# Sums of five and six steps instead of four, transposes behind the sums, packed layer remainders, fewer far steps added by VectorE

**Trace summary.** The page is one execution under the profiler, slowest core; times in us unless marked ns, Lnnn a source line. Parts: engine busy times, 40 slices in busy tenths (PEclk is TensorE's granted clock), DMA queues, the critical chain, the costliest instruction groups (busy, mean ns, idle before and its releaser), DMA issues.

```text
span 1282.6 us, 20245 instructions
## 1 busy us (share of the span) xinstructions
PE 1200.2 (94%) x5952; PEld 418.2 (33%) x5952; DVE 1004.8 (78%) x880; ACT 741.8 (58%) x5301; POOL 604.8 (47%) x646
## 2 busy tenths in 40 slices
PE   0568999999999999999999999999999999999999
PEld 0222333333343333333343333333334333333333
DVE  0299998888827899998935989899971989999970
ACT  0102986755411887988522488798821288797741
POOL 7777777777726777425125777705322720000000
PEclk9889999999999999999999999999999999999999
DMA  6122333232302323222201322312211221111000
GB/s 200 27 68 60 77 77 76 69 77 72 79 25 56 77 77 76 66 59 51 74 25 41 77 77 76 77 52 76 66 41 25 57 59 51 50 58 50 18 1 0
DMA packets 42437, 77.56 MB, mean 60 GB/s; under 512 B 14916, under 2 KB 14916, under 8 KB 42184
## 3 DMA queue, kind: packets, MB, share of 16 engines
q1 hardware_dynamic: 21840, 55.26, 14.3%
q0 software_dynamic: 20480, 21.01, 8.4%
q10 hardware_dynamic: 8, 0.01, 0.0%
HBM read 76.22 MB, written 0.01 MB: 59 GB/s over the span
## 4 chain that ended last, share of the span: by engine, by line
PE 83%; DVE 7%; issue 5%; POOL 4%; DMA 0%; ACT 0%; DVEq 0%
PE t_ps L525 33%; PE z_ps L551 18%; PE t_ps L539 16%; PE t_ps L575 6%; DVE product L448 3%; PE x_ps L502 3%; POOL near_rows L310 2%; PE t_ps L587 2%; DVE far_product L463 2%; POOL rows L314 2%; DVE zb L472 2%; PE t_ps L518 1%; PE t_ps L578 1%; PE t_ps L526 1%; PE t_ps L595 1%
## 5 line engine op out<-in xcount | busy, mean ns | idle before, releaser
L448 DVE TENSOR_TENSOR product<-t_ps,q 128x1024 f32<-128x1024 f32 x504 | 600.8, 1217 | 142.4 <-PE t_ps L526 141.1
L353 ACT ACTIVATE far_product<-far_product 128x64 f32<-128x64 f32 x2544 | 608.8, 242 | 139.7 <-DVE far_product L463 139.5
L314 POOL DMA_INDIRECT rows<-tbl,ids_sb x512 | 483.2, 944 | 389.8 <-PE x_ps L502 239.0
L525 PE MATMUL t_ps<-q,w 64*128 64x512 f32 x1008 | 521.3, 620 | 19.7 <-DVE product L448 12.3
L526 PE MATMUL t_ps<-q,w 64*128 64x512 f32 x1008 | 523.0, 622 | 0.0
L353 ACT ACTIVATION_READ_ACCUMULATOR far_product<-far_product 128x1 f32 x2544 | 478.4, 188 | 0.0
L463 DVE TENSOR_TENSOR far_product<-t_ps,near_rows 128x1024 f32<-128x1024 f32 x256 | 310.9, 1215 | 86.8 <-PE t_ps L540 86.8
L539 PE MATMUL t_ps<-wf,q 64*128 64x512 f32 x512 | 273.4, 616 | 10.7 <-DVE product L448 5.8
L540 PE MATMUL t_ps<-wf,q 64*128 64x512 f32 x512 | 274.1, 617 | 0.0
L525 PEld LDWEIGHTS t_ps<-q,w 64*128 64x128 f32 x1008 | 167.0, 187 | 315.5 <-issue 168.7
L551 PE MATMUL z_ps<-product,ones 128*32 128x512 f32 x2096 | 259.0, 599 | 0.0
(11 more groups left out here) (39 smaller groups left out, 326.8 us busy)
## 6 DMA issues: line engine op xcount, KB each, us to landing
w<-w_steps SPq DMA_DIRECT2D x68, 512.0 KB
wf<-w_far SPq DMA_DIRECT2D x64, 256.0 KB, 2.7
rows<-tbl,ids_sb POOLq DMA_INDIRECT x512, 2.4
near_rows<-tbl,ids_sb POOLq DMA_INDIRECT x128, 2.5
w_sb<-w SPq DMA_DIRECT2D x1, 1792.0 KB, 9.8
w_sb<-w SPq DMA_DIRECT2D x1, 512.0 KB, 10.3
ids_sb<-ids SPq DMA_DIRECT2D x1, 240.0 KB, 8.8
z_last<-dense_t SPq DMA_DIRECT2D x1, 128.0 KB, 9.3
```

The costliest lines, as they stand in the source:

```text
L314: nc.gpsimd.indirect_dma_start(rows[:, s, t, h * E:(h + 1) * E], None, tables[f], bass.IndirectOffsetOnAxis(idx, axis=0)).then_inc(rows_in ...
L353: last = nc.scalar.activation(products[:, j, :], products[:, j, :], ACT.Copy, accum_out=sums[:, j:j + 1])
L448: nc.vector.tensor_tensor(product[:, count % R_SLOTS, :, :], t_ps[:, SLOT_OF[c, n] % T_SLOTS, :, :], by, ALU.mult)\
L525: nc.tensor.matmul(out[:, 0, :], ws[0:64, :], x[0:64], start=True, stop=True)
```

**Old kernel.**

- time, median of 3 runs: 1283.98 us (1283.48 to 1284.29)
- the profiled execution: 1284.77 us, span 1282.6 us
- TensorE busy: 1200.2 us, 94%
- VectorE busy: 1004.8 us, 78%
- ScalarE busy: 741.8 us, 58%
- GpSimd busy: 604.8 us, 47%
- products on VectorE (L448, L463): 760 shown, 1217 and 1215 ns each
- far reductions on VectorE (L472): 97, 1208 ns each
- far additions on ScalarE (L353): 2544 pieces, 159 far steps
- chain that ended last: TensorE 83%, VectorE 7%, issue 5%, GpSimd 4%

**Reference program.**

```python
e = jnp.stack([tbl_f[ids[:, f]] for f in range(40)], axis=1)      # 2048 x 40 x 64
p, q = e[:, rowidx], e[:, colidx]                                 # 780 pairs
z = jnp.einsum('bie,fie,bif->bi', p, param, q)                    # 2048 x 780
h = jnp.concatenate([z, dense_ctx], axis=1)                       # 796
h = jnp.maximum(h @ W_top1 + b_top1, 0.0)                         # 512
h = jnp.maximum(h @ W_top2 + b_top2, 0.0)                         # 256
y = h @ W_top3                                                    # 1
```

**Patch.** Sums are made for groups of 6, 5, 5, 6, 5, 5 near steps, 25 sums per chunk instead of 33, with 10 product buffers instead of 8. A transpose is moved to the next place of a sum where its tile is not needed within the 8 steps after it; the gather has 4 slots instead of 6, and 6 tiles of the next chunk instead of 8 are turned ahead. VectorE adds every sixth far step (`b % 6 == 3`) instead of every fourth, beside the early ones that it added before. The last block of the first layer's input (12 sums and 16 dense rows) is copied by DMA to four bands of 32 partitions, and its four matmuls come first, each on a band of its own. The last layer multiplies four tiles of 128 rows into four column groups. SBUF for all this comes from reusing `h1`.

```diff
-    return (k <= 8 if c == 0 else b < 7) or t == 3
+    return (k <= 8 if c == 0 else b < 7) or b % 6 == 3
...
-G_SLOTS, W_SLOTS, F_SLOTS, T_SLOTS, R_SLOTS, B_SLOTS = 6, 4, 3, 3, 8, 3
-TWICE = 8
+G_SLOTS, W_SLOTS, F_SLOTS, T_SLOTS, R_SLOTS, B_SLOTS = 4, 4, 3, 3, 10, 3
+TWICE = 6
...
-GROUPS = [(first, min(first + GROUP, NR)) for first in range(0, NR, GROUP)]
+GROUPS, _first = [], 0
+while _first < NR:
+    for _size in (6, 5, 5, 6, 5, 5):
+        if _first < NR:
+            GROUPS.append((_first, min(_first + _size, NR)))
+            _first += _size
...
+def _transposes():
+    at = {}
+    for c in range(CHUNKS):
+        if c == 0:
+            first = [k * (k - 1) // 2 + k // 4 for k in range(KP)]
+            wanted = [(0, 0, 0), (0, 0, 1)] + [(first[k] + max(0, k - 2), 0, k + 1) for k in range(1, 9)]
+            wanted += [(42 + 8 * (k - 10), 0, k) for k in range(10, KP)]
+        else:
+            wanted = [(1 + 4 * (k - TWICE) if k < 13 else 32 + 8 * (k - 13), c, k) for k in range(TWICE, KP)]
+        if c + 1 < CHUNKS:
+            wanted += [(126 + 8 * k if c == 0 else 100 + 10 * k, c + 1, k) for k in range(TWICE)]
+        ends = sorted(due(c, end - 1) for _, end in GROUPS)
+        for n, tc, tk in wanted:
+            free = [e for e in ends if e >= n and (c, e) not in at]
+            needed = NEAR_AT[tc][min(r for r in range(NR) if tk in STEPS[r])] if tc == c else NS
+            if (c > 0 or n >= 42) and free[0] <= needed - 8:
+                n = free[0]
+            at.setdefault((c, n), []).append((tc, tk))
+    return at
...
+            def pack(c):
+                sp.wait_ge(z_ready, (c + 1) * NZ)
+                for m in range(H1 // P):
+                    for grp in range(3):
+                        to = 32 * m + grp * LAST_ROWS // 3
+                        sp.dma_start(z_pack[to:to + LAST_ROWS // 3, c, :],
+                                     z_last[32 * grp:32 * grp + LAST_ROWS // 3, :]).then_inc(packed, 16)
...
+                    if c > 0 and n == 2:
+                        pack(c - 1)
...
+            pack(CHUNKS - 1)
...
             def layer1(c):
...
+                pe.wait_ge(packed, 16 * 3 * (H1 // P) * (c + 1))
+                wait_slot(PIECE_SLOT[c, 0])
+                wait_slot(PIECE_SLOT[c, 2])
                 for m in range(H1 // P):
-                    if m % 2 == 0:
-                        wait_slot(PIECE_SLOT[c, m])
+                    rows_used = slice(32 * m, 32 * m + LAST_ROWS + DENSE)
+                    nc.tensor.matmul(piece_bank(c, m), w1_sb[rows_used, NZALL - 1, m * P:(m + 1) * P],
+                                     z_pack[rows_used, c, :], start=True, stop=False)
+                for m in range(H1 // P):
                     for j in range(NZALL - 1):
...
             def layer3(c):
...
-                    last = nc.tensor.matmul(piece_bank(c, PIECES - 1)[0:1, :], w3_sb[:, j:j + 1], h2[:, j, :],
-                                            start=(j == 0), stop=(j == H2 // P - 1))
+                    for t in range(ROWT):
+                        last = nc.tensor.matmul(piece_bank(c, PIECES - 1)[32 * t:32 * t + 32, 0:P], w3_sb[:, j, :],
+                                                h2[:, j, t * P:(t + 1) * P], start=(j == 0), stop=(j == H2 // P - 1))
```

More of the change, by code:

```diff
@@ L69 @@
         SCALAR_ADDED[_c, _b] = SCALAR_ADDED.get(_last, 0) + (not _v)
-GROUP, LAG, FAR_LAG = 4, 2, 2
+LAG, FAR_LAG = 2, 2
 ZT = 64
@@ L74 @@
 LAST_Z = 2 * NR // ZT * ZT
+LAST_ROWS = 2 * (2 * NR - LAST_Z)
 NZF = NB // ROWT * 2 * NF // P
@@ L108, in due @@
     return NEAR_AT[c][r] + 1 + LAG
-GROUPS = [(first, min(first + GROUP, NR)) for first in range(0, NR, GROUP)]
+GROUPS, _first = [], 0
[4 more added lines that the diff above has]
+            _first += _size
 def q_place(c, k):
     return c % 2 * TWICE + k if k < TWICE else TWICE + k
-def transposes_before(c, n):
[L120 to L133, removed]
+def _transposes():
[17 more added lines that the diff above has]
+    return at
+TURNED = _transposes()
+def transposes_before(c, n):
+    return TURNED.get((c, n), [])
 SLOT_OF, TURN_SLOT, PIECE_SLOT, FREED = {}, {}, {}, []
@@ L193, in build @@
         z = sb("z", [P, NZALL - 1, B])
-        z_last = sb("z_last", [P, CHUNKS, B])
+        z_pack = sb("z_pack", [P, CHUNKS, B])
         w1_sb = sb("w1_sb", [P, NZALL, H1])
         w2_sb = sb("w2_sb", [P, H1 // P, H2])
-        w3_sb = sb("w3_sb", [P, H2 // P])
+        w3_sb = sb("w3_sb", [P, H2 // P, 32])
         b1_sb = sb("b1_sb", [P, H1 // P])
@@ L202, in build @@
         h2 = z[:, 0:H2 // P, :]
-        y_sb = h1[0:1, 0, :]
+        y_sb = h1[:, 0, 0:P]
+        z_last = h1[:, H1 // P - 1, :]
         t_ps = ctx.enter_context(nc.psum_tensor("t_ps", [P, T_SLOTS, 2, B], f32))
@@ L211, in build @@
         dense_in = sem("dense_in")
+        packed = sem("packed")
         y_out = sem("y_out")
@@ L267, in _ @@
             sp.dma_start(ids_sb[:, ROWT:, :], by_row[:, ROWT:, :]).then_inc(more_ids_in, 16)
-            sp.dma_start(z_last[96:96 + DENSE, :, :], dense_t.rearrange("d (c b) -> d c b", b=B))\
-              .then_inc(dense_in, 16)
+            for m in range(H1 // P):
+                sp.dma_start(z_pack[32 * m + LAST_ROWS:32 * m + LAST_ROWS + DENSE, :, :],
+                             dense_t.rearrange("d (c b) -> d c b", b=B)).then_inc(dense_in, 16)
             sp.dma_start(w1_sb[:], w1).then_inc(layers_in, 16)
@@ L361, in keep_z @@
                 else:
-                    nc.scalar.copy(z_last[0:96, c, :], z_ps[0:96, :]).then_inc(z_ready, 1)
+                    nc.scalar.copy(z_last[0:96, :], z_ps[0:96, :]).then_inc(z_ready, 1)
             def keep_far(c):
@@ L379, in store @@
                 act.wait_ge(layer_ps, (c + 1) * PIECES)
-                nc.scalar.copy(y_sb, piece_bank(c, PIECES - 1)[0:1, :]).then_inc(layer_sb, 1)
+                nc.scalar.copy(y_sb, piece_bank(c, PIECES - 1)[:, 0:P]).then_inc(layer_sb, 1)
                 act.wait_ge(layer_sb, (c + 1) * PIECES)
-                act.dma_start(y[:, c * B:(c + 1) * B], y_sb).then_inc(y_out, 16)
+                act.dma_start(y[:, c * B:(c + 1) * B].rearrange("o (t b) -> (o t) b", b=P), y_sb[0:P:32, :])\
+                   .then_inc(y_out, 16)
             def first_layer(c):
@@ L567, in layer1 @@
                 pe.wait_ge(layers_in, 80)
-                pe.wait_ge(dense_in, 16)
+                pe.wait_ge(dense_in, 16 * (H1 // P))
                 pe.wait_ge(z_ready, (c + 1) * NZ)
                 pe.wait_ge(far_ready, c + 1)
+                pe.wait_ge(packed, 16 * 3 * (H1 // P) * (c + 1))
+                wait_slot(PIECE_SLOT[c, 0])
+                wait_slot(PIECE_SLOT[c, 2])
                 for m in range(H1 // P):
-                    if m % 2 == 0:
-                        wait_slot(PIECE_SLOT[c, m])
+                    rows_used = slice(32 * m, 32 * m + LAST_ROWS + DENSE)
+                    nc.tensor.matmul(piece_bank(c, m), w1_sb[rows_used, NZALL - 1, m * P:(m + 1) * P],
+                                     z_pack[rows_used, c, :], start=True, stop=False)
+                for m in range(H1 // P):
                     for j in range(NZALL - 1):
[L575 to L579, removed]
+                        last = nc.tensor.matmul(piece_bank(c, m), w1_sb[:, j, m * P:(m + 1) * P], z[:, j, :],
+                                                start=False, stop=(j == NZALL - 2))
+                    last.then_inc(layer_ps, 1)
             def layer2(c):
@@ L639 @@
     w1 = np.zeros((NZALL * P, H1), a["W_top1"].dtype)
-    def w1_block(block):
-        return block if block < NZ - 1 else NZALL - 1
+    last = np.zeros((32, H1), w1.dtype)
+    last[LAST_ROWS:LAST_ROWS + DENSE] = a["W_top1"][FIELDS * (FIELDS - 1) // 2:]
     for r, (k, m) in enumerate(STEPS):
@@ L651 @@
                 blk, grp, s = z_place(2 * r + h)
-                w1[w1_block(blk) * P + 32 * grp + 2 * s + half] = a["W_top1"][pair]
+                if blk < NZ - 1:
+                    w1[blk * P + 32 * grp + 2 * s + half] = a["W_top1"][pair]
+                else:
+                    last[grp * LAST_ROWS // 3 + 2 * s + half] = a["W_top1"][pair]
     for k in range(NEAR, KP):
@@ L659 @@
                 w1[(NZ - 1) * P + (k - NEAR) * 2 * NF + h * NF + i] = a["W_top1"][pair]
-    at = (NZALL - 1) * P + 96
-    w1[at:at + DENSE] = a["W_top1"][FIELDS * (FIELDS - 1) // 2:]
+    for m in range(H1 // P):
+        w1[(NZALL - 1) * P + 32 * m:(NZALL - 1) * P + 32 * (m + 1)] = last
+    w3 = np.zeros((P, H2 // P, 32), a["W_top3"].dtype)
+    w3[:, :, 0] = a["W_top3"].reshape(-1, P).T
     def by_partition(x):
@@ L674 @@
         "b2": np.ascontiguousarray(a["b_top2"].reshape(-1, P).T),
-        "w3": np.ascontiguousarray(a["W_top3"].reshape(-1, P).T),
+        "w3": w3,
     }
```

**Forecast.** VectorE, fed by TensorE through three PSUM slots, was taken to set the pace in mid-chunk. Terms of +72, -20, -15 and some +5 us gave +42 us; about 60% of it was taken, giving 1308 us, range 1278 to 1332.

**Effect.** Change in run time: +4.9%.

The changed kernel takes 1347.24 us (1345.8 to 1347.71), the kernel before 1283.97 us beside it: ratio 1.0491, interval 1.0473 to 1.0509, 4.9% slower. The forecast was 1308 us with a range to 1332 us: the right side, too small.

The account below looks back on a forecast made before the run.

Parts of the forecast that it names:

- Longer sums: At each sum: VectorE's idle time rises from 0.57 to 1.47 us, 37 instead of 19 us per chunk, +72 us in four.
- Transposes behind sums: At either end of a sum or transpose: fewer switches save about 0.1 us each, counted inside the +72 us.
- Fewer reductions on VectorE: Far steps: VectorE adds 79 instead of 97, at 1.13 us each, -20 us.
- Packed layers: First and last layers: -3.9 us per chunk, -15 us in all; waits for second slot and end copies return some 5 us.
- The discount to 60%: Whole kernel: about 60% of +42 us taken, for VectorE's early reduction backlog per chunk and gather waits in the first 100 us.

**Why the prediction was right on the side and wrong in the size.**

**The main cause: a sum is a burst on TensorE that outlasts the steps that VectorE has buffered.** While TensorE sums, it makes no new step, and VectorE lives on the two steps that it still has in PSUM, 2.28 us at one sum of five of the changed kernel. It can go on only when the sum, the transpose behind it and the next step are made, 2.71 + 0.58 + 1.25 = 4.54 us, and 4.54 - 2.28 = 2.26 us is the hole there (the profile shows 2.25 us). A sum of four takes 1.85 us and left 0.83 us of idle time, a sum of two takes about 1 us and left none or 0.29 us, each without a transpose behind it. The kernel was 4.9% slower (1347.24 against 1283.97 us); with sums of four in it, and all else as changed, it took 1295.59 us, 51.7 us less. With sums of two it took 1268.3 us, although TensorE then changes between steps and sums most often. The prediction named this mechanism and this is why it had the right side.

**Longer sums, forecast at +72 us: measured 51.7 us.** The forecast added 0.9 us of idle time per sum to a mean of 0.57 us. It counted that a sum of five needs three rounds of up to four matmuls side by side like a sum of six, which the trace shows (2.77 and 2.78 us). With sums of 6, 6 and 4 steps, whose rounds are all full, the kernel took 1319.42 us: some 28 us are the half-empty rounds, and 24 us the longer burst by itself. The 0.9 us fits a single sum (0.83 us idle at a sum of four, 1.67 us at one of five, both without a transpose). The term was too large, likely because a reduction fills a part of some of the holes (1.23 us idle instead of 2.25 us); no run shows this by itself.

**Transposes behind sums, forecast as a small saving inside the same term: measured 15 to 19 us of loss.** This step was wrong in sign. Two changes between kinds of matmul are spared, about 0.2 us, but the transpose adds 0.58 us to the burst, when VectorE is already running dry; the next step came 3.29 us after the start of such a sum. With each transpose at its own place, 3 of 80 behind a sum instead of 59, the changed kernel took 1327.81 us, 19.4 us less; with sums of four as well it took 1280.42 us, 15.2 us less than with sums of four alone.

**Fewer reductions on VectorE, forecast at -20 us: worth nothing on balance.** This is the step with the largest error on the side that the forecast missed. The prediction took VectorE's busy time as time on the path (18 x 1.13 us), in the same breath in which it gave VectorE more idle time. With the 18 reductions put back into the changed kernel, it took 1343.89 us, 3.4 us less, while VectorE was busy for 20.3 us longer. What they cost beside sums of four, with their smaller holes, was not run.

**Packed layers, forecast at -15 us and 5 us given back: about -4 us, read from the traces.** No run took the packing out alone. In the middle of the kernel they gain: the first layer of a chunk took 21.9 us instead of 24.3 us and the last 0.65 instead of 1.88 us, some 11 us in the three chunks whose layers run there. At the end they lose: twelve small copies, issued at 0.62 us each, hold TensorE idle for 8.68 us, and from the last sum to the end it takes 44.6 instead of 37.5 us. The cost of one such copy had no row in the profile before, and the 5 us given back were set too low.

**The discount to 60%: too much.** The sum stood at +42 us and was cut to +24 us, since VectorE's early backlog and the wait for gathers would hide a part. Little was hidden: the first chunk, which waits for the gathers, grew by 10 us and each of the others by 14 to 16 us, so that some 5 us are missing there, not 18 us.

The forecast was 39 us short, 1308 against 1347 us. By the differences above, some 20 us of that are the reductions, 18 us the discount, 15 us the transposes and 6 us the packing; the term for the longer sums was 20 us too large and so, by luck, brought the forecast 20 us nearer. This split is an estimate, since the parts were not all run alone.

**What to carry to other kernels.**

Where one engine feeds another through a few slots, work of its own that feeds nothing (a sum, a transpose) should come in pieces that, together with the making of the next item, are no longer than what the other has buffered; gathering such pieces to save switches of 0.1 us made holes of 1 to 2 us here, and sums of two instead of four, in a kernel with the rest of this change, took 1.3% less than the kernel before. Busy time taken from an engine that waits in the same stretch may bring nothing: 20 us taken from VectorE went into its idle time. A small copy that is hidden in the middle of a kernel stands bare at its end, so the tail needs a sum of its own.

**What the runs showed of the hardware.**

Twelve DMAs of 8 KB from SBUF to SBUF took 7.42 us to issue on one queue, 0.62 us each, so that the issue was four times as long as the landing of the last one (1.86 us). The chain of waits in the changed kernel shows its end:

```profile
1307.70 0.58 SPq L303
1308.28 0.04 issue
1308.32 1.86 DMA z_pack<-h
1310.18 0.35 issue
```

The Trainium skill, "DMA: Bandwidth & Descriptors", Issuing engines are not separate DMA queues, says that the time to initiate a DMA is usually small relative to the DMA itself. Here it is 0.62 us against 1.86 us for one, and for twelve in a row the larger part by far. No run tried to issue them from several engines.

The idle wait cost more than itself. The granted clock of TensorE in the changed kernel behind it (columns as above; the clock is the number after GpSimd):

```profile
1302.00:1310.00 8.00, 0.00 (x0) 0.00 (x0) 0.00 (x0) 0.89 (x1) 0.00 (x0) 0.71 0.04 12
1310.00:1312.00 2.00, 1.47 (x8) 0.55 (x8) 0.00 (x0) 0.00 (x0) 0.00 (x0) 0.50 0.00 0
1312.00:1314.00 2.00, 2.00 (x6) 0.84 (x3) 0.00 (x0) 0.00 (x0) 0.00 (x0) 0.50 0.00 0
1314.00:1316.00 2.00, 2.00 (x4) 0.83 (x3) 0.00 (x0) 0.00 (x0) 0.00 (x0) 0.61 0.00 0
1316.00:1318.00 2.00, 2.00 (x7) 0.81 (x6) 0.00 (x0) 0.00 (x0) 0.00 (x0) 1.00 0.00 0
```

After 8.68 us in which TensorE did nothing, it ran at 0.50, its 1.2 GHz, to some time between 1314 and 1316 us. The four packed matmuls took 2.09 us instead of the 1.14 us that they take in the middle of the kernel, and the 48 passes of the first layer 22.35 instead of 20.87 us:

```profile
681.88 20.87 PE L615 MATMUL t_ps<-z,w_sb 128*128 128x512 f32 x48
```

Together that is 2.4 us on top of the wait.
